# Moving load issues to one queue, a fourth selection buffer, and a chunked node stage in a four-layer graph network

## What was changed

Three things change. In `setup`, ScalarE issues no DMA any more: SyncE issues the raw loads, the block stores and the loads of x in one order, the bias after all of them; the copies of turned edge fields out of PSUM move from VectorE to ScalarE, and the conversions come some iterations later. In `sorted_edges`, S has four buffers instead of three, and at the end local rows are taken three quads ahead instead of two; `high` shares the memory of `chosen`, and `place` waits for the layout. Layer 2's nodes get a function of their own with seven chunks of seven tiles: the update of x at the end of layer 1's edges moves into it (the first chunk on VectorE, the rest as a cut at zero on ScalarE and an addition on GpSimd), the statistics run inside the tile loop, products and rows have four buffers, and the leaky cut is split as 0.2 x + 0.8 max(x, 0), with the linear part as eight more columns of the weights.

```diff
# setup
-    CONVERT, FLAGS, SPLIT = 13, 25, 43
+    CONVERT, FLAGS, SPLIT = 18, 32, 43
             def _(sp):
+                sp.wait_ge(s["padded"], 2)
+                for k, a in enumerate(src_in):
...
+                    sp.dma_start(raw[0:FULL, k, :], ...).then_inc(loaded[k], 16)
+                    sp.dma_start(raw[FULL:NBP, k, 0:REST], ...).then_inc(loaded[k], 16)
+                    if k == 0:
+                        load_x(0)
+                sp.dma_start(w[:, :, :], ins["L0_gnn_weight"]...).then_inc(s["w_in"], 16)
+                load_x(1)
+                for k in range(5):
+                    sp.wait_ge(loaded[k], 32)
+                    sp.dma_start(blk[:, :, k, :], ...).then_inc(s["blk_out"], 16)
+                for c in range(2, TC):
+                    load_x(c)
                 sp.wait_ge(s["x_last"], 1)
             def _(act):
-                act.wait_ge(s["padded"], 2)
-                for k, a in enumerate(src_in):
...
-                    nc.scalar.dma_start(raw[...]...)          # the same loads and stores
...
+                    if i - 3 in turns:
+                        take_edges(*turns[i - 3])
             def _(dve):
-                    if i - 1 in turns:
-                        take_edges(*turns[i - 1])
# sorted_edges
-        BACK, STR, SR = 5, 3, 3
+        BACK, STR, SR = 5, 3, 4
-        high, part_a = sb("high", [2, WID]), sb("part_a", [2, 1])
+        high, part_a = chosen[0:2, :, :].rearrange("p g k -> p (g k)"), sb("part_a", [2, 1])
                     if k == 0:
                         localize(q)
                         localize(q + 1)
-                    if q + 2 < NQ:
                         localize(q + 2)
+                    if q + 3 < NQ:
+                        localize(q + 3)
                     add(q)
# relation_edges
-                nc.vector.scalar_tensor_tensor(t["x"][:, :, :], t["agg"][:, :, 0:F], 0.0, t["x"][:, :, :], ALU.max, ALU.add)...
# score_nodes, in place of nodes(nc, t, ins, 2)
+    TC, HEADS, RR = 7, 4, 4
+    AHEAD = 12
+            def _(pool):
+                def update(i):
+                    pool.wait_ge(s["cut"], i // TC)
+                    nc.gpsimd.tensor_tensor(t["x"][:, i, :], t["x"][:, i, :], t["agg"][:, i, 0:F], ALU.add).then_inc(s["updated"], 1)
...
+            def _(dve):
...
+                link(nc.vector.scalar_tensor_tensor(t["x"][:, 0:TC, :], t["agg"][:, 0:TC, 0:F], 0.0, t["x"][:, 0:TC, :], ALU.max, ALU.add))
+                for i in range(TC):
+                    bn(i)
+                variance(0)
...
+                for c in range(2):
+                    link(nc.vector.tensor_tensor(folded, w[:, c, 0:F] (twice), att, ALU.mult))
+                    link(nc.vector.reduce_sum(w[:, c, F:WS] ..., folded ..., AX.X))
+                link(nc.vector.tensor_scalar_mul(w[:, :, F:WS], w[:, :, F:WS], 0.2))
+                nc.vector.tensor_scalar_mul(att[:, :, :], att[:, :, :], 0.8).then_inc(s["folds_set"], 1)
+                scales(0)
+                for i in range(TC, AHEAD):
+                    bn(i)
+                for i in range(NT):
+                    weigh(i)         # max(pm, 0) * att, 128x512, read from PSUM
+                    if i + AHEAD < NT:
+                        bn(i + AHEAD)
+                    if i % TC == 1 and i // TC + 1 < NC:
+                        variance(i // TC + 1)
+                    add_up(i)        # sum over the 64 features of a head
+                    if i % TC == 2 and i // TC + 1 < NC:
+                        scales(i // TC + 1)
+                    score(i)         # three small additions, linear part from PSUM
+            def _(act):
+                    # per tile: normalise, copy the transpose of i - 1, take the product of i - 2;
+                    # per chunk: one square root, and one cut of agg at zero, two chunks ahead
```

More of the change, by code:

```diff
@@ L129, in setup @@
     BN = 9
-    CONVERT, FLAGS, SPLIT = 13, 25, 43
-    turns = {17 + u: divmod(u, 2) for u in range(10)}
+    CONVERT, FLAGS, SPLIT = 18, 32, 43
+    turns = {22 + u: divmod(u, 2) for u in range(10)}
     turns.update({45: (5, 0), 46: (5, 1)})
@@ L193, in _, with load_x @@
                 xin = ins["x"]
-                for c in range(TC):
+                def load_x(c):
                     full = min(TC, NT - 1 - c * TC)
@@ L197, in _ @@
                     sp.dma_start(t["x"][:, lo:lo + full, :], xin[lo * P:(lo + full) * P, :].rearrange("(t p) f -> p t f", p=P)).then_inc(x_in[c], 16)
-                    if c == 0:
-                        sp.dma_start(w[:, :, :], ins["L0_gnn_weight"].rearrange("(c p) o -> p c o", p=P)).then_inc(s["w_in"], 16)
+                sp.wait_ge(s["padded"], 2)
+                for k, a in enumerate(src_in):
+                    if k >= 3:
+                        a = a.bitcast(I32)
+                    sp.dma_start(raw[0:FULL, k, :], a[0:FULL * BP * P].rearrange("(p j) -> p j", p=FULL)).then_inc(loaded[k], 16)
+                    sp.dma_start(raw[FULL:NBP, k, 0:REST], a[FULL * BP * P:E].unsqueeze(0)).then_inc(loaded[k], 16)
+                    if k == 0:
+                        load_x(0)
+                sp.dma_start(w[:, :, :], ins["L0_gnn_weight"].rearrange("(c p) o -> p c o", p=P)).then_inc(s["w_in"], 16)
+                load_x(1)
+                for k in range(5):
+                    sp.wait_ge(loaded[k], 32)
+                    sp.dma_start(blk[:, :, k, :], raw[0:NBP, k, :].rearrange("p (j e) -> p j e", e=P)).then_inc(s["blk_out"], 16)
+                for c in range(2, TC):
+                    load_x(c)
                 sp.wait_ge(s["x_last"], 1)
@@ L260, in take, with take_edges @@
                     nc.scalar.copy(t["agg"][:, i, 0:F], pm[i % 2][:, 0:F]).then_inc(taken[i % 2], 1)
+                def take_edges(k, half):
+                    act.wait_ge(edges_turned[half], k + 1)
+                    cols = halves[half]
+                    nc.scalar.copy(t["edges"][:, cols, k], ps[half][:, 0:cols.stop - cols.start]).then_inc(edges_taken[half], 1)
                 act.wait_ge(s["eps_set"], 1)
@@ L274, in _ @@
                 take(NT - 1)
+                take_edges(TAIL, 1)
             @block.vector
@@ L303, in scales @@
                     nc.vector.scalar_tensor_tensor(shift[:, some], mean[:, k, :], -0.5, rstd[:, some], ALU.mult, ALU.mult).then_inc(s["scale_ready"], 1)
[L305 to L308, removed]
                 for i in range(TC):
@@ L961, in sort_here, with place @@
                     sorts(here[:, b % 3, :, :], b).then_inc(s["here_made"], 1)
-                def place(b):
+                def place(b, laid_out):
                     if b >= NBAT:
                         return
+                    dve.wait_ge(s["lanes_set"], laid_out)
                     dve.wait_ge(s["ranked"], b + 1)
@@ L998, in lay_out @@
                     first = lane[0:2, :, :].rearrange("p g k -> p (g k)")
-                    link(nc.vector.tensor_scalar(high[:, :], first, 1.0 / P, 63.5 / P, ALU.mult, ALU.subtract))
-                    link(nc.vector.tensor_scalar_add(high[:, :], high[:, :], MAGIC))
-                    link(nc.vector.tensor_scalar_add(high[:, :], high[:, :], -MAGIC))
+                    link(nc.vector.tensor_scalar(high, first, 1.0 / P, 63.5 / P, ALU.mult, ALU.subtract))
+                    link(nc.vector.tensor_scalar_add(high, high, MAGIC))
+                    link(nc.vector.tensor_scalar_add(high, high, -MAGIC))
                     link(nc.vector.tensor_scalar_mul(first, first, t["row_no"][0:2, 0:1]))
-                    nc.vector.scalar_tensor_tensor(past[0:2, g % 2, :], high[:, :], part_a[:, 0:1], first, ALU.mult, ALU.add).then_inc(s["lanes_set"], 1)
+                    nc.vector.scalar_tensor_tensor(past[0:2, g % 2, :], high, part_a[:, 0:1], first, ALU.mult, ALU.add).then_inc(s["lanes_set"], 1)
                 def compare_ends(g):
@@ L1068, in _ @@
                 compare_ends(0)
-                place(0)
-                place(1)
+                place(0, 1)
+                place(1, 1)
                 for b in range(NBAT):
@@ L1083, in _ @@
                         if i == 1:
-                            place(b + 2)
+                            place(b + 2, g + 2 if o > n - 4 and g + 1 < NG else g + 1)
                         if i == 2:
@@ L1306, in _ @@
                 dve.wait_ge(added, NBAT * G * 2)
-                nc.vector.scalar_tensor_tensor(t["x"][:, :, :], t["agg"][:, :, 0:F], 0.0, t["x"][:, :, :], ALU.max, ALU.add).then_inc(zeroed, 1)
-                dve.wait_ge(zeroed, 3)
             @block.tensor
@@ L1323, in _, with score_nodes, sb, bank @@
                 batches(pe, batch, U)
+def score_nodes(nc, t, ins):
+    TC, HEADS, RR = 7, 4, 4
+    NC, REP, D = NT // TC, H // HEADS, F // HEADS
+    WS = F + 2 * HEADS
+    AHEAD = 12
+    ctx = ExitStack()
+    with ctx:
+        def sb(n, shape, dt=F32):
+            return ctx.enter_context(nc.sbuf_tensor("n2_" + n, shape, dt))
+        def bank(n):
```

(158 more changed lines are left out.)

## The program it belongs to

```python
edge_index = jnp.stack([src, dst])
h = jnp.maximum(_layernorm(x), 0.0)
x = x + segment_sum(edge_weight[:, None] * (h @ L0_w)[dst], src) + L0_bias
h = jnp.maximum(_layernorm(x), 0.0)
x = x + relu(segment_sum(all_msg[edge_type, src] * edge_weight1 * sigmoid(gate), dst))
h = jnp.maximum(_layernorm(x), 0.0)
# layer 2: 4 heads of 64, softmax over ALL edges and self loops
g = (h @ L2_W).reshape(n, 4, 64)
scores = einsum(leaky_relu(g[src], 0.2), a_src) + einsum(leaky_relu(g[dst], 0.2), a_dst)
x = x + segment_sum(g[src] * softmax(scores, axis=0)[:, :, None], dst) + L2_b
h = jnp.maximum(_layernorm(x), 0.0)
x = x + gat_layer_3(h)          # 8 heads of 32, softmax per destination
```

## The kernel as it stood

| what | value |
|---|---|
| median of 3 runs | 5788.78 us |
| the profiled execution's own time | 5789.41 us |
| its span in the trace | 5787.6 us |
| TensorE busy | 4364.2 us (75%) |
| VectorE busy | 4018.0 us (69%) |
| GpSimd busy | 3330.7 us (58%) |
| ScalarE busy | 2502.5 us (43%) |
| mean granted TensorE clock | 0.804 of full speed |

### Its profile

The page is one execution under the profiler, slowest core; times in us unless marked ns, Lnnn a source line. Parts: engine busy times, 40 slices in busy tenths (PEclk is TensorE's granted clock), DMA queues, the critical chain, the costliest instruction groups (busy, mean ns, idle before and its releaser), DMA issues. The chain is left out here.

```text
span 5787.6 us, 77694 instructions
## 1 busy us (share of the span) xinstructions
PE 4364.2 (75%) x14421; PEld 2712.8 (47%) x14421; DVE 4018.0 (69%) x13247; ACT 2502.5 (43%) x7551; POOL 3330.7 (58%) x3529
## 2 busy tenths in 40 slices
PE   4677788978899997888888546666666567777774
PEld 3355566665344443333333334444444345555553
DVE  5566666666322226666666778888888789999998
ACT  3266666777222220000000135555544466777673
POOL 3677776760000006777777347777776377777772
PEclk9799999999999996556566668777887768778777
DMA  7899777877444443333333124444443355555553
GB/s 236 308 327 282 218 257 232 257 243 203 131 145 145 145 146 116 105 106 105 106 105 106 59 66 112 113 113 113 112 113 101 100 157 160 161 161 160 160 159 112
DMA packets 537844, 904.66 MB, mean 156 GB/s; under 512 B 74646, under 2 KB 397047, under 8 KB 532290
## 3 DMA queue, kind: packets, MB, share of 16 engines
q0 software_dynamic: 162608, 464.27, 26.7%
q1 hardware_dynamic: 370222, 431.87, 24.4%
q10 hardware_dynamic: 4580, 4.01, 0.2%
HBM read 594.94 MB, written 308.81 MB: 156 GB/s over the span
## 5 line engine op out<-in xcount | busy, mean ns | idle before, releaser
L1420 POOL DMA_INDIRECT a_rows<-head_table,a_index x1664 | 1589.8, 955 | 533.0 <-issue 379.3
L1256 POOL DMA_INDIRECT e_rows<-msg_table,e_index x832 | 788.3, 947 | 1156.5 <-DVE e_index L1267 922.4
L1744 PE MATMUL a_psum<-a_rows,a_S 128*128 128x272 f32 (+1 forms) x3328 | 1211.2, 524 | 68.3 <-DVE agg L1639 67.4
L1319 PE MATMUL e_psum<-e_rows,e_S 128*128 128x256 f32 x1664 | 873.4, 641 | 183.0 <-DMA e_rows<-msg_table,e_index 111.8
L1220 POOL DMA_INDIRECT sorted<-e_sent,e_index x832 | 807.4, 970 | 335.5 <-issue 205.2
L1744 PEld LDWEIGHTS a_psum<-a_rows,a_S 128*128 128x128 f32 x3328 | 824.0, 264 | 282.5 <-DVE agg L1639 111.0
L1639 DVE TENSOR_TENSOR agg<-agg,a_psum 128x128 f32 (+2 forms) x3328 | 812.1, 284 | 79.0 <-PE a_psum L1744 59.4
L1319 PEld LDWEIGHTS e_psum<-e_rows,e_S 128*128 128x128 f32 x1664 | 389.6, 286 | 666.9 <-DMA e_rows<-msg_table,e_index 278.8
L1046 DVE TENSOR_TENSOR x<-x,e_pred 128x256 f32 x1072 | 450.6, 420 | 346.2 <-PE e_pred L1165 197.7
L737 PE MATMUL n_pm<-agg,n_hT 128*128 128x512 f32 x1568 | 687.6, 596 | 0.0
L1165 PE MATMUL e_pred<-e_back,e_S 128*128 128x256 f32 x2144 | 563.5, 401 | 58.0 <-issue 30.5
(11 more groups left out here) (291 smaller groups left out, 5906.9 us busy)
## 6 DMA issues: line engine op xcount, KB each, us to landing
e_back<-sorted SPq DMA_DIRECT2D x268, 520.0 KB, 4.9
msg_table<-n_msg SPq DMA_DIRECT2D x49, 2048.0 KB, 7.5
a_loc_row<-loc_step SPq DMA_DIRECT2D x104, 512.0 KB
e_loc_row<-loc_half SPq DMA_DIRECT2D x104, 256.0 KB
a_rows<-head_table,a_index POOLq DMA_INDIRECT x1664
sorted<-e_back SPq DMA_DIRECT2D x24, 1040.0 KB
sorted<-zero SPq DMA_DIRECT2D x24, 1040.0 KB
sorted<-s_zeros POOLq DMA_DIRECT2D x16, 1040.0 KB
```

What stands on the lines that cost most here:

```text
L1256: nc.gpsimd.indirect_dma_start(rows[:, u, g, :], None, t["msg_table"][:, :], bass.IndirectOffsetOnAxis(ap=index[:, u, g:g + 1], axis=0)).t ...
L1319: last = nc.tensor.matmul(p_sum[g // 2][:, g % 2, :], S[:, u % 2, g, :], rows[:, u, g, :], start=True, stop=True)
L1420: nc.gpsimd.indirect_dma_start(rows[:, u, g, 0:F + H], None, t["head_table"][:, :], bass.IndirectOffsetOnAxis(ap=index[:, u, g:g + 1], axi ...
L1744: nc.tensor.matmul(p_sum[g % 4][:, 0:WL], S[:, u, g, :], rows[:, u, g, 0:WL], start=True, stop=True).then_inc(s["sum_done"], 1)
```

## Measured

New time over old: 0.9895, so faster.

The kernel after takes 5725.77 us (median of 4 runs, 5724.9 to 5734.88) against 5790.15 us before on the same chip: a ratio of 0.9895, 95% interval [0.9879, 0.9911]. Its span in the profiled execution is 5723.2 us, 64.4 us less than before.

What follows compares the result with a forecast made beforehand. Two of three places were taken to set the end, since each stage ends with a barrier. Preparation -31, layer 0's tail +2 and layer 2's nodes -36 give -65 us: 5724 us, range 5698 to 5754.

Steps and rivals of the forecast that it cites:

- 31 us less from the preparation: Preparation, layer 0's start: with SyncE issuing the loads and stores, it ends at 112 us instead of about 143, 31 us less.
- 2 us more from layer 0's tail: End of layer 0, 60 quads: localizing three ahead costs 0 to 0.1 us per quad, +2 us.
- 36 us less from layer 2's nodes: Layer 2's node stage: loop begins about 25 us earlier, 16 less over 49 tiles, 5 given back; 36 us less.
- worst case of 5812 us: Whole kernel: tail costs 25 us, VectorE at 3.5 us a tile eats layer 2's gain, preparation stays at 143; slower 0.03.
- 20 us there: Front of layer 2's nodes: chunked, the loop begins about 25 us earlier, 5 us given back by longer first weights and folding.
- the pace: Layer 2's tile loop: with four rows VectorE sets it, at 2.6 us a tile against 2.92, 16 us less over 49 tiles.
- ScalarE's waits for a row's store: Old layer 2 node loop: two tiles take 5.84 us, ScalarE waiting for a row's store.
- make VectorE wait for a transfer issued a quad and a half earlier: Layer 0's tail: the transfer takes 3.7 us to land, so VectorE waits 0 to 0.1 us per quad, +2 us.
- the fourth S would save nothing: Layer 0's tail: VectorE and TensorE wait for each other, not for S, so a fourth S saves nothing.
- The normalisation loop can start near 15 us: Preparation: with SyncE issuing, the loop starts near 15 us; ScalarE's first square root came only at 50.87 us before.
- The end at 112 us: Preparation: the stage ends at 112 us instead of about 143 us, 31 us less.
- GpSimd's fills and additions as the last bound: End of preparation: after the late bias GpSimd still has 49 additions and 16 fills, 17 MB needing some 55 us.

## Review

### Why the prediction was right in its sum and wrong in its parts

The forecast was 5724 us, as the sum of three terms: 31 us less from the preparation, 2 us more from layer 0's tail, 36 us less from layer 2's nodes. The measured time is 5725.77 us, but the terms came out at about -10, +10 and -56 us. Two forecasts were 21 and 8 us too good and one 20 us too bad, which leaves the three together at -57 us. The last 8 us of the measured 64 come from stretches that the change hardly touches, and the largest of them differs between profiles of one code by up to 7 us. So the agreement is luck. The forecast's worst case of 5812 us does not follow from its own prices either: a tail that costs 25 us and no gain elsewhere give 5814, and 3.5 us a tile would be slower still.

**The main cause of the gain is layer 2's node stage.** The stretch from layer 1's last addition to layer 2's first edge load fell from 182.2 to 125.7 us, and the kernel before with that stage alone runs at 0.9894 [0.9874, 0.9914] of the time before, the same as the whole change (0.9895). Of the 56.5 us, 19.7 come from the front: the first weighing follows 21.1 us after layer 1's last addition instead of 40.8, since one chunk is updated and measured instead of all 49 tiles. The forecast had 20 us there, and that was right. The other 36.7 us are the tile loop, from 136.9 to 100.2 us between the first and last weighing.

**The step that failed there is the pace.** The forecast took 2.6 us a tile, from 0.7 for the weighing, 0.3 for the statistics, 0.7 for the sum and 0.5 for the scores, and nearly all the rest for waits and GpSimd's interference. The four parts were right: they measured 0.68, 0.31, 0.67 and 0.48 us, 2.14 in all, partly overlapped. The 0.4 us a tile on top, some 20 us over 49 tiles, is the term that failed: a step measured 2.09 us (100.2 us over 48 steps), VectorE waited 3.4 us in the whole loop, and its weighing was not slowed. The rows of the old loop were also read wrongly: ScalarE's waits for a row's store were named as what held the old loop. They were back-pressure. VectorE waited for a row only 5 us in 139. Runs took the old loop apart: with the loop written out, so that no address is worked out in registers, it took 120.2 us and the kernel 17 us less; with four row buffers on top, 103.5 us and 32 us less in all, because the weighing went from 1032 to 722 ns, 15.2 us over 49 tiles. The new stage has both. What its other parts (linear columns folded into the weights, the weighing straight from PSUM, statistics inside the loop) give on top is 3 us of loop, while 37 of the 49 statistics, 15.4 us of VectorE, have moved into it. This split goes by one order of adding the parts; another order may shift a few us.

VectorE is busy in the new loop for 95.4 of 102 us, so the long waits of the other engines are once more for an engine that is at work. Between 3254 and 3356 us in the kernel after:

```profile
ACT n_std L1481 <- DVE n_var L1420: 22.3, 6, 5.0
PE n_pT L1525 <- DVE src_score L1446: 21.7, 5, 5.1
...
DVE n_weighed L1432 <- ACT n_row L1491: 7.5, 10, 4.1
```

ScalarE waits 22.3 us for the six variances of later chunks, and TensorE 21.7 us for the scores, but VectorE waits only 7.5 us for a row, 4.1 of them ahead of the first weighing. At most 3.4 us are to be had from its waits; the rest of the loop is its own work, 9.2 us of it variances and scales.

**Interference was a term that the new loop hardly has.** Why the weighing from PSUM is never held up, and why the old one was, fits what the runs show: 0.69 us or 1.15 us for the same instruction with both inputs in SBUF, by whether GpSimd's addition had started before it, and 0.67 to 0.69 us for all 49 with one input in PSUM, although GpSimd adds nearly twice as often there (91 additions against 49). The Trainium skill says this in "SBUF — State Buffer", section "Who interferes with whom": a VectorE instruction with two SBUF inputs contends with a GpSimd instruction that reads SBUF, the one that starts first blocks the other, and one with at most one SBUF input doesn't contend outside the 2-port modes. The traces agree, with the numbers just given.

**Layer 0's tail: the mechanism was right, its size was off.** The forecast said that local rows taken three quads ahead (a quad is four blocks of 128 rows, loaded back by one transfer) would make VectorE wait for a transfer issued a quad and a half earlier, that the fourth S would save nothing, and put the cost at 0 to 0.1 us a quad, 2 us in all. The 60 loads took 156.7 instead of 146.4 us, 0.17 us a quad. With the lead put back to two they took 145.9 us, and the whole kernel 5720.36 us. The term was sized with the median landing of 3.7 us, and a quad and a half of 2.44 us is just that, so the wait vanishes at the median. What the trace names are four transfers that VectorE waits for, 4.9 us in all: one wait of 1.54 us at 1401.72 us leaves TensorE idle for 2.06 us. TensorE's waits for VectorE grow by 8.0 us (16.3 to 24.3) with it; the rest of the 10.3 us was not taken apart.

**The preparation: -31 forecast, -10 to -15 measured.** "The normalisation loop can start near 15 us" failed. ScalarE's first square root did come to 17 us, but VectorE's program has the statistics of two tiles of the second chunk ahead of the first tile's step, and that chunk, issued at 23.0 us behind the raw arrays, landed at 39.1. The loop began at 41.7 us instead of 56.7, and from there to layer 0 it took 88 to 92 us, as before (87.8): the 15 us at the start are the gain, and nothing behind it got shorter. With the second chunk moved forward the loop began at 24.3 us, but VectorE then waited 14.6 us for the third chunk until 48.7 us, and layer 0 began at 130.5 us, within what the preparation as changed shows (129.9 to 134.0). So one chunk alone gains nothing; what all of x early would give was not tried. The end at 112 us rested on a second step that failed, GpSimd's fills and additions as the last bound, 55 us from the bias on. The bias landed at 66.3 us, which makes 121 by the same working, and GpSimd then waited 16.0 us for normalised tiles: it followed the loop. What makes up the loop's 88 us stays open. An earlier load of the bias and earlier gathers were not tried either.

### What to carry to other kernels

An engine's long total wait for a buffer does not say that the buffer sets the pace: look at whether the engine behind it ever runs dry, and at whether its own instructions have two durations. Where they do, the phase against another engine is what a buffer, a written-out loop or another place for an operand changes. And in an engine's program order, taking work further ahead is only free if what it waits for lands well inside that lead; a lead that the median landing of 3.7 us just filled cost 10.3 us over 60 loads here (156.7 against 146.4 us).

### What the runs showed that was not expected

More row buffers sped up VectorE's instructions, not its waits: the mean weighing fell from 1032 to 722 ns, and GpSimd's addition rose from a median of 727 to 983 ns in exchange. Writing the same loop out made the weighing slower (866 to 1032 ns) and the kernel still 17 us faster, mostly because the leaky cut fell from 620 to 419 ns (9.9 us), the waits ahead of it by 5.5 us, and the short gaps ahead of the small copies by 4.9 us. Which of this is the registers' and which the phase's was not taken apart.

Every profile also has such long instructions in the preparation. VectorE's arithmetic on the statistics of a chunk, five steps on 128x7 values, is the same for each chunk. In the kernel after, while GpSimd does not yet add the bias and while it does:

```profile
60.35 0.17 DVE L309 SCALAR_TENSOR_TENSOR s_var<-s_var,s_diff 128x7 f32<-128x7 f32 x1
...
74.32 2.77 DVE L309 SCALAR_TENSOR_TENSOR s_var<-s_var,s_diff 128x7 f32<-128x7 f32 x1
```

From 69.55 to 77.02 us the five steps take 7.5 us instead of 0.9, beside GpSimd's additions of the bias. No run moves these additions out of the way.

And three terms of the forecast, each wrong by 8 to 21 us, gave a sum that was right within 2 us: a total that agrees is no evidence for its parts.
